# Experts of a two-layer attention kernel: every token through masked products of all experts, or each expert on its own tokens

### Which function is being tuned?

```python
x = layernorm(x + attn_causal_rope(x))
z = layernorm(x, ln1_w, ln1_b)
y = x + softmax(q @ k.T / sqrt(8)) @ v @ w_proj           # q, k, v = z @ w_qkv
z2 = layernorm(y, ln2_w, ln2_b)
e = argmax(z2 @ gate_w + gate_b)                          # one of 8 experts per token
out = layernorm(x + y + gelu(z2 @ w1[e]) @ w2[e])         # w1: 8 x 128 x 512, w2: 8 x 512 x 128
```

### Which lines change?

Each token is sent only through its own expert. The tokens of a block are ranked within their expert (a count over the one-hot rows by a triangular matmul and running sums), and each expert gets whole tiles of 32 slots; 24 tiles hold any split of 512 tokens. GpSimd sends the rows to their slots in DRAM by indirect DMA, SyncE loads them back in slot order, TensorE turns them. In six rounds of four tiles, each tile's weights are copied into a staging buffer (by GpSimd; at the end w1 by ScalarE), TensorE makes the hidden layer with slots on partitions (up), turns it, and makes the output (down). The output rows go to DRAM and are gathered back by indirect DMA. In the diff below, the removed bodies that stand in the listing above are left out. All weights of the experts are loaded once into SBUF. The slots in DRAM are zeroed at the start. The clearing of the key rows is cut into four pieces, one ahead of each block's key split, and the DMAs of the ones row are issued behind the key rows of all blocks.

```diff
-WSLOTS = 3
-PSLOTS = 4
-UNIT_AT = (20, 25, 30, 36, 41, 46, 52, 57)
-UNIT_STEPS = 5
-TANH_AT = {28: 0, 33: 1, 38: 2, 44: 3}
-BACK_AT = 63
+TS = 32
+NT = 24
+ROUNDS = NT * TS // P
+SORTED = NT * TS
+UP_AT = (26, 32, 38, 44, 50, 56)
+SORTED_AT = (24, 25)
+TANH_AT = {at + 2: r for r, at in enumerate(UP_AT)}
...
+def side_order(at, turn, down):
+
+    ops = [(at[r], "up", r) for r in range(ROUNDS)]
+    ops += [(at[r] + turn, "turn", r) for r in range(ROUNDS)]
+    ops += [(at[r] + down, "down", r) for r in range(ROUNDS)]
+    return [(SORTED_AT[n], "sorted", n) for n in range(2)] + sorted(ops)
+
+
+IN_SHADE = side_order(UP_AT, 5, 7)
+AT_END = side_order(tuple(30 + 6 * r for r in range(ROUNDS)), 8, 13)
...
+        zsl = early[:, 0:SORTED].rearrange("p (r d) -> p r d", d=D)
+        yS = zsl
+        W2 = early[:, S:3 * S]
...
+        xg = [early[:, 2 * BLK:3 * BLK], qa[:, :]]
+        hTs2 = ka
+        stage = sb("expert_stage", [P, 7, HID])
+        w1s = [stage[:, g, :] for g in range(4)]
+        w2s = [stage[:, 4 + g, :] for g in range(3)] + [early[:, 3 * BLK:4 * BLK]]
...
+        z_sorted = nc.dram_tensor("z_sorted", (SORTED, D), F32, kind="Internal").ap()
+        y_sorted = nc.dram_tensor("y_sorted", (SORTED, D), F32, kind="Internal").ap()
...
@@ SyncE @@
-            sp.wait_ge(rows_clear, 1)
-            for at in (ROWS, HALF + ROWS):
-                sp.dma_start(kaf[at:at + 1, :, :].rearrange("o h (c t) -> o (h c) t", t=P),
-                             onesf[0:1, :].unsqueeze(1).to_broadcast([1, PAIRS * S // P, P])).then_inc(ld_pad, 16)
...
+            for n in range(ROUNDS // 2):
+                sp.dma_start(z_sorted[2 * n * P:2 * (n + 1) * P, :].rearrange("(r p) d -> p r d", p=P),
+                             QS[:, :, :].bitcast(F32)).then_inc(z_clear, 16)
...
                 if b < 2:
                     query_rows(1, b)
+            sp.wait_ge(rows_clear, 1)
+            for at in (ROWS, HALF + ROWS):
+                sp.dma_start(kaf[at:at + 1, :, :].rearrange("o h (c t) -> o (h c) t", t=P),
+                             onesf[0:1, :].unsqueeze(1).to_broadcast([1, PAIRS * S // P, P])).then_inc(ld_pad, 16)
...
+            def sorted_rows(b):
+
+                sp.wait_ge(m_sent, 16 * TB * (b + 1))
+                sp.dma_start(zsl, z_sorted.rearrange("(r p) d -> p r d", p=P)).then_inc(m_sorted, 16)
...
+            sp.dma_start(W1[:, :].rearrange("p (e n) -> p e n", e=E), w1_d.rearrange("e p n -> p e n")).then_inc(ld_m, 16)
+            W2v = W2.rearrange("p (e c n) -> p e c n", e=E, c=TB)
+            for e in range(E):
+                sp.dma_start(W2v[:, e], w2_d[e].rearrange("(c p) n -> p c n", p=P)).then_inc(ld_m, 16)
...
@@ TensorE @@
+            def m_ranks(b):
                 pe.wait_ge(m_oh, b + 1)
...
+                mm(ps[:, 7, 0:(TB + 1) * E], onesf[:, :], small[:, 0:(TB + 1) * E], True, False)
+                mm(ps[:, 7, 0:TB * E], before[:, :], oh[:, :, :].rearrange("p i e -> p (i e)"), False, True).then_inc(m_rank, 1)
+            def side_free(b, k, needs=0):
                 turn_taken(2)
...
+                pe.wait_ge(m_taken, b * OPS + (k if b < NB - 1 else max(k - 3, needs)))
+            def m_sorted_turn(b, k, n):
+                pe.wait_ge(m_sorted, 16 * (b + 1))
+                side_free(b, k)
+                for r in range(4 * n, min(ROUNDS, 4 * n + 4)):
+                    last = nc.tensor.transpose(ps[:, side_bank(b, k), r % 4 * P:(r % 4 + 1) * P], zsl[:, r, :], ident[:, :])
+                last.then_inc(m_side, 1)
+            def m_up(b, k, r):
+                pe.wait_ge(m_w1, 4 * (b * ROUNDS + r + 1))
+                side_free(b, k, 2)
+                for g in range(4):
+                    last = mm(ps[g * TS:(g + 1) * TS, side_bank(b, k), :], slots(4 * r + g), w1s[g])
+                last.then_inc(m_side, 1)
+            def m_hid_turn(b, k, r):
+                pe.wait_ge(m_hid, b * ROUNDS + r + 1)
+                side_free(b, k)
+                for c in range(TB):
+                    last = nc.tensor.transpose(ps[:, side_bank(b, k), c * P:(c + 1) * P], xg[r % 2][:, c * P:(c + 1) * P], ident[:, :])
+                last.then_inc(m_side, 1)
+            def m_down(b, k, r):
+                pe.wait_ge(m_w2, 4 * (b * ROUNDS + r + 1))
+                side_free(b, k, 1 + [(n, q) for _, n, q in AT_END].index(("turn", r)))
+                for c in range(TB):
+                    for g in range(4):
+                        last = mm(ps[g * TS:(g + 1) * TS, side_bank(b, k), 0:D], hTs2[:, c * P + g * TS:c * P + (g + 1) * TS],
+                                  w2s[g][:, c * P:(c + 1) * P], c == 0, c == TB - 1)
+                last.then_inc(m_side, 1)
+            side_op = dict(sorted=m_sorted_turn, up=m_up, turn=m_hid_turn, down=m_down)
...
@@ ScalarE, at the end @@
-            for c in range(TB):
-                tanh(NB - 1, c)
+            act.wait_ge(m_owner, NB)
+            for r in range(ROUNDS + 1):
+                if r < ROUNDS:
+                    if r:
+                        act.wait_ge(m_side, (NB - 1) * OPS + 1 + [(n, q) for _, n, q in AT_END].index(("up", r - 1)))
+                    for g in range(4):
+                        e = act.value_load(owner[0:1, 4 * r + g:4 * r + g + 1], min_val=0, max_val=E - 1)
+                        nc.scalar.activation(w1s[g], W1[:, bass.ds(e * HID, HID)], ACT.Copy).then_inc(m_w1, 1)
+                if r:
+                    tanh(NB - 1, r - 1)
...
@@ GpSimd @@
+            def rows_sent(b):
+                pool.wait_ge(m_dest, b + 1)
+                if b == 0:
+                    pool.wait_ge(z_clear, 16 * ROUNDS // 2)
+                for i in range(TB):
+                    nc.gpsimd.indirect_dma_start(out=z_sorted, out_offset=bass.IndirectOffsetOnAxis(ap=dest[:, i:i + 1], axis=0),
+                                                 in_=zb[:, i, :], in_offset=None).then_inc(m_sent, 16)
+            def rows_back(b):
+                order = [(n, q) for _, n, q in (IN_SHADE if b < NB - 1 else AT_END)]
+                pool.wait_ge(m_owner, b + 1)
+                if b == 0:
+                    pool.wait_ge(ld_m, 16 * (1 + E))
+                for r in range(ROUNDS):
+                    mine = [pool.value_load(owner[0:1, t:t + 1], min_val=0, max_val=E - 1) for t in range(4 * r, 4 * r + 4)]
+                    if b < NB - 1:
+                        if r:
+                            pool.wait_ge(m_side, b * OPS + 1 + order.index(("up", r - 1)))
+                        for g, e in enumerate(mine):
+                            nc.gpsimd.tensor_copy(w1s[g], W1[:, bass.ds(e * HID, HID)]).then_inc(m_w1, 1)
+                    if r:
+                        pool.wait_ge(m_side, b * OPS + 1 + order.index(("down", r - 1)))
+                    for g, e in enumerate(mine):
+                        nc.gpsimd.tensor_copy(w2s[g], W2[:, bass.ds(e * HID, HID)]).then_inc(m_w2, 1)
+                for r0, r1 in ((0, 4), (4, ROUNDS)):
+                    pool.wait_ge(m_taken, b * OPS + 1 + order.index(("down", r1 - 1)))
+                    nc.gpsimd.dma_start(y_sorted[r0 * P:r1 * P, :].rearrange("(r p) d -> p r d", p=P), yS[:, r0:r1, :]
+                                        ).then_inc(m_stored, 16)
+                pool.wait_ge(m_stored, 32 * (b + 1))
+                for i in range(TB):
+                    nc.gpsimd.indirect_dma_start(out=zb[:, i, :], out_offset=None, in_=y_sorted,
+                                                 in_offset=bass.IndirectOffsetOnAxis(ap=dest[:, i:i + 1], axis=0)).then_inc(m_back, 16)
             link(nc.gpsimd.memset(V[:, :], 1.0))
-            nc.gpsimd.memset(oks[:, :], 0.0).then_inc(init, 1)
+            link(nc.gpsimd.memset(oks[:, :], 0.0))
+            pool.sem_inc(init, 1)
             for a in (1, 2):
                 pool.sem_inc(A[a]["pv"], 2 * LEAD)
                 pool.sem_inc(A[a]["exp"], 2)
             for b in range(NB):
+                if b:
+                    pool.wait_ge(A[1]["k_split"], b)
+                for at in (ROWS, HALF + ROWS):
+                    part = slice(b * PAIRS * S // NB, (b + 1) * PAIRS * S // NB)
+                    link(nc.gpsimd.memset(KA[at:at + ROWS, part].bitcast(F32), 0.0))
+                if b == NB - 1:
+                    pool.sem_inc(rows_clear, 1)
                 split_k(b)
...
@@ VectorE, route @@
+                if b == 0:
+                    dve.wait_ge(ld_k, 16)
+                    link(nc.vector.memset(cum[:, 0, :], 0.0))
+                for i in range(TB):
+                    ins = tt(cum[:, i + 1, :], cum[:, i, :], oh[:, i, :], ALU.add)
+                    if i < TB - 1:
+                        link(ins)
                 ins.then_inc(m_oh, 1)
...
+                dve.wait_ge(m_rank, b + 1)
+                count = ps[:, 7, TB * E:(TB + 1) * E]
+                marks = wide[:, 0:E * BLK // TS].rearrange("p (e k) -> p e k", e=E)
```

(151 more changed lines are left out.)

78 lines of the change are left out of this document (19 added, 59 removed).

### Where does the old version spend its time?

How to read it: one execution, slowest core, us unless ns; L and a number is a source line. 1 busy time by engine, 2 the same in 40 slices (tenths; PEclk the granted TensorE clock), 3 DMA queues, 4 the chain that set the end, 5 groups by cost and what they waited for, 6 DMA issues and landing times.

```text
span 1304.0 us, 22822 instructions
## 1 busy us (share of the span) xinstructions
PE 1097.7 (84%) x9300; PEld 444.8 (34%) x9300; DVE 437.5 (34%) x1074; ACT 775.0 (59%) x874; POOL 244.8 (19%) x274
## 2 busy tenths in 40 slices
PE   3408879899889639999999999899999899996667
PEld 1204334334334213333333333333333333333223
DVE  3541251510520360000434221444321534323765
ACT  0206658779779409999756567766567766562000
POOL 9203111110100000000022221022220022220334
PEclk8758798989999758999889899999999899998789
DMA  4766202000061151001001012001100001110010
GB/s 111 147 107 118 35 33 35 34 2 3 27 87 27 25 98 50 1 2 24 12 17 33 17 33 57 11 25 34 33 26 26 1 25 33 33 33 17 24 49 24
DMA packets 52922, 49.88 MB, mean 38 GB/s; under 512 B 3536, under 2 KB 39248, under 8 KB 52816
## 3 DMA queue, kind: packets, MB, share of 16 engines
q1 hardware_dynamic: 52752, 48.33, 17.9%
q10 hardware_dynamic: 64, 0.07, 0.0%
HBM read 38.56 MB, written 9.44 MB: 37 GB/s over the span
## 4 chain that ended last, share of the span: by engine, by line
PE 74%; DVE 13%; DMA 4%; issue 3%; POOL 2%; ACT 2%; SPq 2%; DVEq 0%; ACTq 0%; POOLq 0%
PE ps L381 71%; PE ps L386 3%; POOL key_rows L900 2%; DMA k_scratch<-parts 2%; ACT probs L782 2%; DMA query_rows<-neg_shift_final 2%; DVE early_late L1220 1%; DVE row_low L1191 1%; DVE early_late L1231 1%; DVE squares_blockdiag L1252 1%; DVE early_late L1260 1%; DVE ln_stats L961 1%; DVE ln_newton L956 0%; DVE ln_newton L954 0%; DVE squares_blockdiag L1253 0%
## 5 line engine op out<-in xcount | busy, mean ns | idle before, releaser
L782 ACT ACTIVATE probs<-ps 128x1024 f32<-128x1024 f32 (+3 forms) x832 | 751.7, 1003 | 327.0 <-PE ps L381 324.9
L381 PE MATMUL ps<-probs,values 128*9 128x256 f32 (+1 forms) x6528 | 443.8, 386 | 7.2 <-DVE q_rotated L1108 7.0
L381 PE MATMUL ps<-query_rows,key_rows 33*128 33x512 f32 (+3 forms) x1664 | 328.6, 462 | 39.4 <-DMA query_rows<-neg_shift_final 30.2
L381 PE MATMUL ps<-early_late,parts 128*128 128x512 f32 x512 | 261.8, 636 | 29.6 <-DVE early_late L1231 28.0
L381 PEld LDWEIGHTS ps<-query_rows,key_rows 33*128 33x128 f32 x1664 | 139.4, 192 | 261.1 <-issue 137.4
L381 PEld LDWEIGHTS ps<-probs,values 128*9 128x9 f32 x6528 | 145.6, 91 | 233.7 <-issue 136.3
L896 POOL TENSOR_TENSOR early_late<-h_cols,early_late 128x512 f32<-128x512 f32 x64 | 74.9, 1173 | 499.9 <-DVE early_late L1220 330.5
L381 PEld LDWEIGHTS ps<-early_late,parts 128*128 128x128 f32 x512 | 90.0, 196 | 154.3 <-issue 143.0
L875 POOL TENSOR_SCALAR_AFFINE_SELECT probs<-probs 128x256 f32<-128x256 f32 x128 | 52.2, 409 | 309.3 <-ACT probs L782 306.9
L896 POOL TENSOR_TENSOR early_late<-early_late 128x512 f32<-128x512 f32 x64 | 74.6, 1166 | 176.6 <-PE ps L381 176.1
L1108 DVE COPY q_rotated<-ps 128x512 f32<-128x512 f32 x32 | 22.1, 691 | 234.3 <-PE ps L381 234.1
(11 more groups left out here) (137 smaller groups left out, 464.9 us busy)
## 6 DMA issues: line engine op xcount, KB each, us to landing
parts<-in_w SPq DMA_DIRECT2D x32, 512.0 KB, 3.8
query_rows<-q_scratch SPq DMA_DIRECT2D x64, 128.0 KB
key_rows<-k_scratch SPq DMA_DIRECT2D x20, 256.0 KB, 7.3
q_scratch<-parts SPq DMA_DIRECT2D x8, 512.0 KB, 5.8
k_scratch<-parts SPq DMA_DIRECT2D x8, 512.0 KB, 5.7
key_rows<-k_scratch SPq DMA_DIRECT2D x16, 192.0 KB, 7.0
early_late<-in_xT SPq DMA_DIRECT2D x4, 256.0 KB, 5.2
early_late<-in_cos SPq DMA_DIRECT2D x4, 256.0 KB, 5.4
```

Source lines behind the costliest of these rows:

```text
L381: return nc.tensor.matmul(out, l, r, start=start, stop=stop, skip_group_check=True)
L782: nc.scalar.activation(Pr[:, i % 2, 2 * p:2 * p + 2, lo:BLK], score_banks(t, p)[:, :, lo:BLK], ACT.Exp, scale=SCALE).then_inc(s["exp"], 1)
```

### What were the times without the change?

| | before |
|---|---|
| median of 3 runs | 1318.41 us (1308.98 to 1332.99) |
| the profiled execution | 1305.86 us, span 1304.0 us |
| mean granted TensorE clock | 0.907 of full speed |
| busy, PE / PEld | 1097.7 us (84%) / 444.8 us (34%) |
| busy, ACT | 775.0 us (59%) |
| busy, DVE | 437.5 us (34%) |
| busy, POOL | 244.8 us (19%) |
| chain that ended last | PE 74%, DVE 13%, DMA 4% |
| DMA | 49.88 MB, mean 38 GB/s |

### What happened to the run time?

New time over old: 0.868, so faster.

The kernel after takes 1140.1 us (median of four runs, 1131.51 to 1147.56), the kernel before 1314.3 us (median of four, 1308.98 to 1332.99, the three of the table above among them). The ratio, which goes by fast runs alone, is 0.868, with a 95% interval of 0.859 to 0.877: 13% less time, 174 us. The forecast was 1188 us with 1155 to 1225 as its range, so the gain was larger than any case in it. The profiled execution of after took 1131.51 us, its span 1129.7 us. The four runs of after form two pairs, 1131.5 and 1132.8 us at a mean granted clock of 0.88, 1147.4 and 1147.6 us at 0.87; what parts them is open.

A forecast was written before the change was run, and what follows sets the result against it. TensorE was taken to set the pace where the change acts. Saving 3 x 42 = 126 us in the blocks plus 15 in the tail, less 11 in the opening, gave 130 us off 1318.4: 1188 us, range 1155 to 1225.

The forecast's parts named there:

- What the change takes away: Three blocks with experts beside attention: masked products, 65 us a block on TensorE, go with their masks, 68 us in all.
- What it adds: Same blocks: six up rounds at 1 us, six down rounds at 2 us, all turns at 5 us, 23 us a block.
- The allowance for late rows and staging: Same blocks: 3 us a block taken off the saving for late rows, staging and two more tanh.
- The strong counter-case: GpSimd's late copies and indirect transfers make TensorE wait about 7 us in each of 18 rounds; time near 1315; within 2%: 0.04.
- TensorE sets the pace: Second attention, where the change acts: TensorE was taken to set the pace, 29.7 us per group of 16 steps without experts.
- The tail: After the last attention group, 116 us: six short rounds replace 64 products, rows cross DRAM twice; 15 us saved.
- The opening: Kernel start: key rows clear some 16 us sooner, but the ones row goes out last; attention begins near 112, 11 us lost.

### Why was the prediction wrong?

A gain of 130 us was forecast and 174 us were measured. The direction and the cause were right, the size was not. The main cause of the measured time is that TensorE, which sets the pace of the three blocks of the second attention with experts beside them, lost its masked products: these blocks fell from 575.95 to 408.1 us together, 167.8 of the 174.3 us between the two profiled executions. When in the kernel before only the product matmuls were cut, seven of every eight of them to a quarter of their columns, TensorE's product time fell by 35.0 us a block and the block by 33.0 us.

- **What the change takes away.** The prediction put 65 us of products and the masks beside it, 68 us in all, on the path of every block. From start to next start they took 67 us a block. Right.
- **What it adds: the term that was mis-sized.** A block now has six up rounds (hidden layer of four tiles), six turns (four transposes each) and six down rounds (output of four tiles). The prediction estimated 1 us for an up round, 2 us for a down round and 5 us for all turns, 23 us a block. Up measured 0.98 us. Down measured 0.98 us, half of the estimate. The turns measured 0.58 us each, 3.5 us together. With the sorted rows' transposes, which the prediction left out, that is 16 us. The down rounds alone made 6 of the 7 us. Two us is what 32 instructions cost at the 68 ns that the prediction had read from the values matmuls. But nearly all of those stream 256 columns (6016 of the 6528; the rest stream 128), and 68 ns is busy time; from start to next start 16 of them take 0.98 us at full clock, 61 ns each. The down matmuls stream 128 columns in four strips and come at 0.98 / 32 = 31 ns each.
- **The allowance for late rows and staging, 3 us a block.** There was nothing to pay for. TensorE waited in these blocks for ScalarE, for VectorE and for issue, 3.8 to 4.8 us in sum, and never for GpSimd or a DMA. The strong counter-case, 7 us of waiting in each of 18 rounds, did not occur at all.
- **Idle time: a term put at nothing.** TensorE's idle time in a block fell from 8.6 to 4.4 us. Of the 8.6 us, 6.2 had gone to waits for VectorE's masks and products, which went away with them. The prediction had no term for this.
- **Together.** 42 us a block were forecast and 56 us measured. Of the 14 us, 7 are the added work, 4 the idle time and 3 the allowance; the removed work, 67 us instead of 68, takes 1 back. The remaining 1 is not assigned; TensorE's mean granted clock in these blocks rose from 0.96 to 0.99.
- **"TensorE sets the pace", 29.7 us a group** (16 steps of 128 keys). This was wrong for the groups without experts: with half of every exp of the second attention left out they took 27.2 us, so 29.7 us was ScalarE's pace. It did not spoil the sum, which was made of removed and added work. In the blocks with experts the statement holds: 10.5 us of extra down matmuls made a block at full clock 10.1 us longer, and a third less work for ScalarE made the first block only 5.4 us shorter.
- **The tail.** 15 us of gain were taken, 16.7 us measured (115.6 to 98.9 us), which no experiment took apart.
- **The opening.** 11 us of loss were taken, because the ones row now leaves behind the last key rows. The mechanism was right: TensorE idled 41.9 us for that row, and with that row alone sent earlier, ahead of the third block's parts, the first scores began at 76.57 instead of 105.13 us. The size was 4.6 us, not 11: the last key rows were taken to leave 16 us sooner than before, and they left 25 us sooner (91.98 against 117.40). By the end of the first attention the loss had grown to 9.8 us, but for another reason, a stretch at the lower clock (below); that the sum came near the 11 us is luck.

So the whole miss lies in the three blocks: 41.8 us of the 44 us by which the gain exceeded the forecast. The step that failed is the cost of the added work, and in it the down round, taken at 2 us where it takes 0.98: 18 us in three blocks. Behind it come 12.5 us of idle time that went and was put at nothing, and 9 us of allowance for waits that did not occur.

The Trainium skill, "TensorE: Matmul & The Clock Gate", in the section "Why this matters for your kernels", says that small matmuls whose outputs start at PSUM partitions 0, 32, 64 and 96 land in separate column groups and run at the same time, and gives 2.38 times for three of them. The trace agrees and goes further: the up round has 8 instructions over 512 columns in 0.98 us, while four product instructions over 512 columns took 1.92 us in the kernel before (864.32 to 866.24), so eight would take 3.84 us one after the other: four strips gave 3.9 times. The rows of before:

```profile
864.32 1.98 PE L381 MATMUL ps<-early_late,parts 128*128 128x512 f32 x4
866.24 0.74 PE L381 MATMUL ps<-query_rows,key_rows 33*128 33x512 f32 x4
```

### What carries over to other kernels?

- Price packed matmuls from start to next start in a timeline, per instruction and per column streamed. A group's busy time is no measure for them, as rows of different strips overlap and each lists its full length.
- A busy engine need not be the one that sets the pace. TensorE and ScalarE were both listed busy 99% of a stretch in which ScalarE set the pace; the ends of matmuls are modelled in the profile. Halve one engine's work and look at the group's length before an amount is called slack.
- When work is moved within an in-order queue to free its front, ask which first use waits for it. Here TensorE idled 41.9 us for one row of ones, and with that row sent earlier the first scores came 28.6 us sooner.

### What did the runs show of the hardware?

**The same instructions, another clock.** Between the first attention's group copies at 352.25 and 392.40, after took 40.15 us where before took 35.21 (347.96 to 383.17). The instructions and their spacing agree to 0.1 us up to the group copy. Then the granted clock differs. Windows of after:

```profile
346.00:352.00 6.00, 4.09 (x16) 1.29 (x16) 3.56 (x7) 3.19 (x4) 0.00 (x0) 1.00 0.00 0
352.00:358.00 6.00, 4.92 (x40) 3.02 (x44) 1.59 (x3) 2.44 (x3) 0.00 (x0) 0.70 0.00 0
358.00:362.00 4.00, 4.00 (x36) 1.80 (x32) 1.24 (x5) 2.08 (x3) 0.00 (x0) 0.60 0.00 0
```

and of before, shifted by the 4.3 us between the two:

```profile
342.00:348.00 6.00, 3.80 (x16) 1.07 (x14) 3.81 (x8) 2.90 (x4) 0.00 (x0) 1.00 0.00 0
348.00:354.00 6.00, 5.20 (x60) 2.95 (x60) 1.67 (x4) 3.88 (x4) 0.00 (x0) 1.00 0.00 0
354.00:358.00 4.00, 3.14 (x45) 1.25 (x41) 2.53 (x7) 2.85 (x3) 0.00 (x0) 1.00 0.41 150
```

TensorE was busy for 4.09 and 3.80 of 6 us just before, with waits between, and in after its clock then left the full level (2.4 GHz) for a time at the lower one (1.2 GHz), in before it did not. After and the three kernels built from it had this group at 40.2 to 41.7 us, and before and the one built from it at 35.2 us. What decides it is open. The later start alone does not: the kernel with the ones row sent earlier began this group at 329.96, ahead of before, and took 41.4 us. In after it costs 4.9 us, as much as the later start of the attention.

**Indirect DMAs.** An indirect DMA of 128 rows of 512 bytes held GpSimd for 0.97 us, the next began 1.28 us after it, and it landed 2.2 us (to DRAM) and 2.5 us (from DRAM) after its issue. A copy of 128x512 float32 by GpSimd took 0.61 us in the median, and up to 1.08 us. All of it stayed out of sight in the three blocks beside attention. In the tail both ways are in sight: TensorE waited 11.9 us for the sorted rows, and on the way back 9.3 us from the last store at 1112.18 to the addition at 1121.44.

**A DMA behind others.** In the kernel before, ahead of all key and query rows, the two transfers of the ones row landed 4.5 and 6.1 us after their issue. In after the row landed 10.0 us after its issue behind the last key rows, and with the row sent earlier 16.1 us after it behind eight query-row transfers. The Trainium skill, "DMA: Bandwidth & Descriptors", in the section "Queues, rings and completion order", states that each DMA engine consumes the descriptors of a ring in order. Both longer waits agree with that; the order alone was not tested.
